# First projections of three feed-forward stages as seven block products, in a four-layer float32 kernel

## What was changed

The first projection of a group is a product of weights (256 x 1024 or, gate and up together, 256 x 2048) with `gT` (256 x 512). Both are cut in two by two blocks, and the result comes from seven block products instead of eight, by Strassen's scheme in Winograd's form. A block of the weights is 128 input features by 512 (layer 3: 1024) hidden features, a block of tokens 256 wide. GpSimd forms four sums of weight blocks (once for each expert, and once for layers 2 and 3), VectorE four sums of token blocks (`mix`) after each modulation. The hidden rows are taken in `M` steps of 256 (2, in layer 3 it is 4), whose products are interleaved. Products add up in PSUM where they can; ScalarE copies intermediate values out, and VectorE adds the rest. The loops over groups are unrolled, and in the first expert's group some routing work moves ahead.

```diff
-                self.tmp = W.take(512)
+                self.mix = [W.take(256) for _ in range(4)]
...
+        def pool_weight_sums(g, Q, n, u):
+            a11, a12, a21, a22 = Q.blocks[u]
+            s2, s3, s4 = Q.extra[u]
+            done = Q.s["f_sum"]
+            nc.gpsimd.tensor_tensor(s3, a11, a21, ALU.subtract).then_inc(done.sem, 1)
+            after(g, done, 4 * n + 1)
+            nc.gpsimd.tensor_tensor(a21, a21, a22, ALU.add).then_inc(done.sem, 1)
+            after(g, done, 4 * n + 2)
+            nc.gpsimd.tensor_tensor(s2, a21, a11, ALU.subtract).then_inc(done.sem, 1)
+            after(g, done, 4 * n + 3)
+            nc.gpsimd.tensor_tensor(s4, a12, s2, ALU.subtract).then_inc(done.sem, 1)
...
-                for j in range(FJ):
...
-                    after(pe, Q.s["f_he"], t * FJ + (j - 3))
-                    for k in range(KC):
-                        ins = nc.tensor.matmul(HB[j % 4], Q.w1[u][:, k, j * P:(j + 1) * P], Q.gT[:, k, :],
-                                               start=(k == 0), stop=(k == KC - 1))
+            def product(bank, w, m, h, first=True):
+                for i in range(2):
+                    at = (2 * m + i) * P
+                    ins = nc.tensor.matmul(bank[:, 256 * i:256 * i + 256], w[:, at:at + P], h,
+                                           start=first and i == 0, stop=i == 1, skip_group_check=True)
+                return ins
...
+                def A(m):
+                    after(pe, *Q.summed(t, "c11", m - 1))
+                    product(BANK_C, a12, m, b21).then_inc(done, 1)
+                def B(m):
+                    after(pe, *(Q.summed(t, "left", m - 2) if Q.kind == "l3" else Q.part(t, "h21", m - 2)))
+                    product(BANK_A[m % 2], a11, m, b11).then_inc(done, 1)
+                def C(m):
+                    after(pe, *Q.summed(t, "c12", m - 2))
+                    product(BANK_D[m % 2], s1, m, t1).then_inc(done, 1)
+                def D_(m):
+                    after(pe, *Q.part(t, "p1", m))
+                    product(BANK_A[m % 2], s2, m, t2, False).then_inc(done, 1)
+                def E(m):
+                    after(pe, *Q.part(t, "u2", m))
+                    product(BANK_A[m % 2], s3, m, t3, False).then_inc(done, 1)
+                def F_(m):
+                    after(pe, *Q.summed(t, "c22", m))
+                    product(BANK_D[m % 2], s4, m, b22, False).then_inc(done, 1)
+                def G(m):
+                    after(pe, *Q.part(t, "u3", m))
+                    product(BANK_A[m % 2], a22, m, t4, False).then_inc(done, 1)
...
+                # experts and layer 2: B0 B1 A0 D0 D1 C0 C1 E0 E1 A1, turn, F0 G0 F1 G1, turn
+                # layer 3: B0 A0 C0 D0 B1 A1 E0 D1 C1 G0 E1 F0 B2 G1 A2 D2 F1 C2 E2 B3 A3 G2 D3 F2 C3 E3, turn, G3 F3
...
+                nc.vector.tensor_tensor(t3, b22, b12, ALU.subtract)
+                ch.link(nc.vector.tensor_tensor(t1, b12, b11, ALU.subtract))
+                ch.link(nc.vector.tensor_tensor(t2, b22, t1, ALU.subtract))
+                nc.vector.tensor_tensor(t4, b21, t2, ALU.subtract).then_inc(Q.s["f_h"].sem, 1)
...
+            def c11(t, m):
+                out = places(t, m)[0]
+                after(v, *Q.product(t, "A", m))
+                after(v, *Q.part(t, "p1", m))
+                nc.vector.tensor_tensor(out, two(BANK_C), out, ALU.add).then_inc(Q.s["f_summed"].sem, 1)
...
+            def first_part(t, m):
+                out = Q.held[m % 2][0] if Q.kind == "l3" else Q.hidden_at(m, 0)
+                after(a, *Q.product(t, "B", m))
...
+                nc.scalar.activation(out, two(BANK_A[m % 2]), ACT.Copy).then_inc(s["f_part"].sem, 1)
...
+            following(g, "l1")
+            weight_sums(0)
             pool_hot(g, 0)
...
             gather(0)
             pool_hot(g, 1)
+            pool_hot(g, 2)
             gather(1)
-            for i in range(2, len(GROUPS)):
-                pool_hot(g, i)
+            pool_hot(g, 3)
             for t in range(NG):
+                if t + 1 < NG:
+                    weight_sums(t + 1)
                 if t + 2 < NG:
                     gather(t + 2)
                 scatter(t)
```

More of the change, by code:

```diff
@@ L1294, in __init__ @@
                     self.w1, self.w2 = fc1, fc2
+                    spare = Region(x.rearrange("p t d -> p (t d)"))
+                    extra = [[spare.take(512) for _ in range(3)] for _ in range(2)]
                 elif kind == "l2":
@@ new lines, in __init__ @@
+                if kind == "l3":
+                    self.blocks = [(l3_gate[:, 0, :], l3_gate[:, 1, :], l3_up[:, 0, :], l3_up[:, 1, :])] * 2
+                else:
+                    self.blocks = [(w[:, 0, 0:512], w[:, 1, 0:512], w[:, 0, 512:F], w[:, 1, 512:F]) for w in self.w1]
+                self.extra = extra
+                self.M = 4 if kind == "l3" else 2
+                self.s = signals("f_xn f_a f_h f_y f_done" + {"moe": "", "l2": " f_yt f_bk", "l3": ""}[kind], NG)
+                if kind == "l3":
+                    self.products = ("B0 A0 C0 D0 B1 A1 E0 D1 C1 G0 E1 F0 B2 G1 A2 D2 F1 C2 E2 B3 A3 G2 D3 F2 C3 E3 G3 F3"
+                                     ).split()
+                    self.sums = ("c11_0 c11_1 c22_0 left_0 c22_1 c12_0 left_1 c11_2 right_0 c12_1 right_1 c22_2 c11_3 "
+                                 "left_2 c12_2 right_2 c22_3 left_3 c12_3 right_3").split()
+                    self.parts = ("p1_0 gl_0 u2_0 p1_1 u3_0 u2_1 gl_1 u3_1 p1_2 gr_0 u2_2 gl_2 gr_1 u3_2 p1_3 gl_3 u2_3 "
+                                  "gr_2 u3_3 gr_3").split()
+                else:
+                    self.products = "B0 B1 A0 D0 D1 C0 C1 E0 E1 A1 F0 G0 F1 G1".split()
+                    self.sums = "c11_0 c22_0 c22_1 c11_1 c12_0 c12_1".split()
+                    self.parts = ("p1_0 p1_1 u2_0 u2_1 h11_0 u3_0 u3_1 h22_0 h22_1 h11_1 h21_0 h12_0 h21_1 h12_1"
+                                  ).split()
@@ L1303, in __init__ @@
+                self.s |= signals("f_product", NG * len(self.products))
+                self.s |= signals("f_summed", NG * len(self.sums))
+                self.s |= signals("f_part", NG * len(self.parts))
+                self.s |= signals("f_sum", 4 * (E8 if kind == "moe" else 1))
                 if kind == "moe":
@@ L1305, in __init__, with counted, product, summed @@
                     self.s |= signals("f_in0 f_in1 f_ga0 f_ga1", NG // 2 * 64)
+            def counted(self, order, t, name, m):
+                if m < 0:
+                    t, m = t - 1, m + self.M
+                return t * len(order) + order.index(f"{name}{m}") + 1 if t >= 0 else 0
+            def product(self, t, name, m):
+                return self.s["f_product"], self.counted(self.products, t, name, m)
+            def summed(self, t, name, m):
+                return self.s["f_summed"], self.counted(self.sums, t, name + "_", m)
@@ L1307, in build_program, with part, hidden_at @@
+            def part(self, t, name, m):
+                return self.s["f_part"], self.counted(self.parts, t, name + "_", m)
+            def hidden_at(self, m, quarter):
+                low, right = quarter // 2, quarter % 2
+                at = 4 * low + 2 * m
+                return self.hid[:, at:at + 2, 256 * right:256 * right + 256]
         LAST = [psS[:, 0:D], psS[:, 512:512 + D], psP[:, 0:D], psP[:, 512:512 + D]]
         def is_last_expert(Q, t):
-            return Q.kind == "moe" and isinstance(t, int) and t == NG - 1
+            return Q.kind == "moe" and t == NG - 1
@@ new lines, in build_program, with two @@
+        BANK_A = [psP[:, 0:512], psP[:, 512:1024]]
+        BANK_D = [psO[:, 0:512], psO[:, 512:1024]]
+        BANK_C = psW1[:, :]
+        def two(ap):
+            return ap.rearrange("p (a b) -> p a b", b=256)
+        def pool_weight_sums(g, Q, n, u):
[9 more added lines that the diff above has]
+            nc.gpsimd.tensor_tensor(s4, a12, s2, ALU.subtract).then_inc(done.sem, 1)
@@ new lines, in pe_ff, with turn, hidden @@
+        def pe_ff(pe, Q):
+            M = Q.M
+            def turn(n, k):
+                if k == 0:
+                    after(pe, Q.s["f_xn"], n + 1)
+                    after(pe, Q.s["f_h"], n)
+                ps = (psW0, psW1)[k]
+                for r in range(4):
+                    ins = nc.tensor.transpose(ps[:, r * P:(r + 1) * P], Q.xn[:, r, k * P:(k + 1) * P], ident)
+                if k == KC - 1:
+                    ins.then_inc(Q.s["f_a"].sem, 1)
+            def product(bank, w, m, h, first=True):
[4 more added lines that the diff above has]
+                return ins
+            def hidden(t, u, ahead):
+                a11, a12, s1, a22 = Q.blocks[u]
+                s2, s3, s4 = Q.extra[u]
+                t1, t2, t3, t4 = Q.mix
+                b11, b21, b22 = Q.gT[:, 0, 0:256], Q.gT[:, 1, 0:256], Q.gT[:, 1, 256:512]
+                s = Q.s
+                done = s["f_product"].sem
+                def A(m):
[19 more added lines that the diff above has]
```

(267 more changed lines are left out.)

84 lines of the change are left out of this document (40 added, 44 removed).

## What the kernel has to compute

```python
# layer 1: 8 experts, each takes the 512 tokens with the largest gate
g = _ln(tok[idx_flat], mlp_g, mlp_b).reshape(k_cap, E, d)
y = jnp.einsum('ked,ehd->keh', g, fc1s) + b1s
y = jax.nn.gelu(y, approximate=True)
y = jnp.einsum('keh,edh->ked', y, fc2s) + b2s
tok = tok.at[idx_flat].add((y * w[..., None]).reshape(-1, d))
...
# layer 2
x = x + g_mlp * (jax.nn.gelu(_modulate(_layernorm(x), sh_mlp, sc_mlp) @ W1 + b1, approximate=False) @ W2 + b2)
...
# layer 3
nx = _ada_rmsnorm(x, time_emb, w_norm2, t2_w1, t2_b1, t2_w2, t2_b2)
gate = jax.nn.gelu(nx @ w_gate, approximate=False)
x = x + gate * (nx @ w_up) @ w_down
```

## Baseline

| What | Value |
|---|---|
| Time, median of 3 runs | 2763.15 us (2759.25 to 2764.06) |
| Span of the profiled execution | 2765.5 us |
| TensorE matmul, busy | 2553.8 us, 92% |
| VectorE, busy | 1544.1 us, 56% |
| ScalarE, busy | 1062.2 us, 38% |
| GpSimd, busy | 439.6 us, 16% |
| TensorE's share of the chain that ended last | 81% |
| Mean granted clock of TensorE, share of full | 0.962 |

### Its profile

One profiled execution on the slowest core, in us unless ns is written; L12 is line 12 of the kernel. 1 busy time (PEld: TensorE's weight loads), 2 busy tenths in 40 slices (PEclk: granted clock), 3 DMA queues, 4 the chain that ended last, 5 costly groups with the idle time before them and its releaser, 6 DMA issues.

```text
span 2765.5 us, 61215 instructions
## 1 busy us (share of the span) xinstructions
PE 2553.8 (92%) x24673; PEld 1796.7 (65%) x24673; DVE 1544.1 (56%) x3588; ACT 1062.2 (38%) x2136; POOL 439.6 (16%) x432
## 2 busy tenths in 40 slices
PE   6997899999999849997999999997998899699999
PEld 5886466666666536675888888884443677456555
DVE  5888678878788573112555555443333599722221
ACT  5885456555565402211323333322111677310110
POOL 2322001011010013422011111010000455300000
PEclk9999899999999959998999999998999999899999
DMA  5000000000000143534000000000000233100000
GB/s 210 3 2 2 20 27 26 23 30 23 23 30 23 42 113 93 142 90 137 1 0 0 0 0 0 0 1 0 0 0 0 77 108 113 51 8 16 8 15 16
DMA packets 72126, 101.97 MB, mean 37 GB/s; under 512 B 10865, under 2 KB 50289, under 8 KB 71473
## 3 DMA queue, kind: packets, MB, share of 16 engines
q1 hardware_dynamic: 65840, 91.46, 10.3%
q0 software_dynamic: 6144, 8.56, 1.6%
HBM read 67.20 MB, written 32.80 MB: 36 GB/s over the span
## 4 chain that ended last, share of the span: by engine, by line
PE 81%; DMA 7%; DVE 6%; issue 2%; ACT 2%; POOL 1%; SPq 1%; DVEq 0%; ACTq 0%; POOLq 0%
PE psW L322 16%; PE psW L315 9%; PE psS L1377 8%; DMA rotated<-work 6%; PE psP L437 4%; PE psP L1343 4%; PE psP L430 4%; PE psP L1337 4%; PE psS L1371 4%; PE psO L1337 4%; PE psO L1343 4%; PE psS L381 3%; PE psO L414 3%; PE psW L529 3%; PE psO L346 2%; PE psP L397 2%
## 5 line engine op out<-in xcount | busy, mean ns | idle before, releaser
L322 PE MATMUL psW<-r,work 128*128 128x512 f32 x1024 | 483.4, 606 | 1.0 <-DVE work L773 1.0
L1270 POOL TENSOR_TENSOR work<-work 128x512 f32<-128x512 f32 x128 | 132.0, 1042 | 1147.1 <-DVE work L807 1147.1
L322 PEld LDWEIGHTS psW<-r,work 128*128 128x128 f32 x1024 | 181.3, 192 | 163.6 <-issue 157.9
L315 PE MATMUL psW<-work,r 128*128 128x128 f32 x2048 | 244.2, 278 | 1.0 <-DVE work L773 1.0
L315 PEld LDWEIGHTS psW<-work,r 128*128 128x128 f32 x2048 | 235.6, 193 | 3.5 <-DVE work L773 1.4
L1377 PE MATMUL psS<-r,work 128*128 128x256 f32 x960 | 211.2, 381 | 5.7 <-DVE work L1450 5.3
L1377 PEld LDWEIGHTS psS<-r,work 128*128 128x128 f32 x960 | 181.2, 190 | 33.2 <-DVE work L1450 6.1
L1184 ACT ACTIVATE work<-work 128x512 f32<-128x512 f32 x128 | 80.1, 626 | 277.2 <-DVE work L786 277.2
L1534 ACT ACTIVATE work<-psP 128x512 f32<-128x512 f32 x64 | 38.2, 597 | 285.9 <-PE psO L1337 285.9
L529 PE MATMUL psW<-work,r 128*128 128x128 f32 x1024 | 135.0, 286 | 7.3 <-ACT work L1084 6.5
L1450 DVE TENSOR_TENSOR work<-work,psO 128x512 f32<-128x512 f32 x64 | 44.0, 688 | 168.0 <-ACT work L1534 168.0
(11 more groups left out here) (284 smaller groups left out, 4652.3 us busy)
## 6 DMA issues: line engine op xcount, KB each, us to landing
r<-in_l_fc SPq DMA_DIRECT2D x16, 1024.0 KB
rotated<-work SPq DMA_DIRECT2D x60, 256.0 KB
work<-mod_rows SPq DMA_DIRECT2D x64, 128.0 KB, 2.8
work<-rotated SPq DMA_DIRECT2D x30, 256.0 KB
r<-in_l_w SPq DMA_DIRECT2D x2, 3072.0 KB, 14.4
x<-in_x SPq DMA_DIRECT2D x8, 512.0 KB, 9.7
gather_table<-work SPq DMA_DIRECT2D x32, 128.0 KB, 1.8
moe_sum<-work SPq DMA_DIRECT2D x32, 128.0 KB, 1.7
```

The lines of the kernel that those rows point to most:

```text
L315: ins = nc.tensor.matmul(ps[:, q * P:(q + 1) * P], w[:, k, lo + q * P:lo + (q + 1) * P], L.hT[:, k, :], start=(k == 0), stop=(k == KC - 1))
L322: ins = nc.tensor.matmul(ps[:, 0:width], L.hT[:, k, :], w[:, k, lo:lo + width], start=(k == 0), stop=(k == KC - 1))
L1270: nc.gpsimd.tensor_tensor(E, E, halves(L.rs)[i].unsqueeze(2).broadcast_to([P, 8, N]), ALU.mult).then_inc(L.s[f"prob{i}"].sem, 1)
```

## A guess before measuring

The prediction took TensorE to bound the kernel where the change acts. Savings of 45 us in the groups less 7 us of losses gave 38 us, so 2725 us, with a range of 2713 to 2746 us.

## Measured

New time over old: 0.9846, so faster.

The changed kernel takes 2718.41 us, the median of 4 runs (2715.86 to 2719.12), against 2761.43 us before (4 runs, 2759.25 to 2764.06). The ratio is 0.9846, 95% interval 0.9831 to 0.9861: 43 us, or 1.5%, faster. The run that was profiled took 2719.1 us, with a span of 2716.9 us.

The account below looks back on a forecast made before the run.

Parts of the forecast that it names:

- TensorE bounds the groups, so fewer columns are less time: Expert and gated stages: TensorE's matmuls follow without a gap; an eighth of the first projections' columns goes, at half width.
- The work added to VectorE and ScalarE hides behind TensorE: Each quarter of a gated group: VectorE gets 3.4 us and ScalarE 3.0 us, against TensorE's 6.2 us.
- 45 us saved in the groups: First projections: 13.7 to 12.3 us in 16 expert or plain groups, 27.5 to 24.6 us in 8 gated: 22 + 23.
- the 0.22 us taken for a record of 256 columns: Price of each half-width product instruction, from the second projection's 14.08 us for 64 instructions, against half of 0.43 us.
- 7 us lost at the stages' starts: Token mixes hide under a second projection except at each stage's start, 5 us in all; first expert's reordered routing about 2 us.
- The strongest way to a slower kernel: GpSimd's weight sums make each of eight experts wait 6 us, copies alternating with GELU force ScalarE reloads: about 2775 us; slower 0.06.

## Looking back

### Why the prediction was right, and which of its terms were not

The cause of the 43 us is the eighth of TensorE's columns that the seven products save. With the eighth product put back alone, and all copies, sums and written-out loops left as they are, the kernel took 2775.73 us instead of 2718.41 us, and the period of each group grew by the repeated records' full time (1.73 us for an expert, 3.46 us for a gated group). Writing out the loops of the kernel before, alone, gave a ratio of 1.0001 (0.999 to 1.0012).

- **TensorE bounds the groups, so fewer columns are less time.** Right. Inside the groups of the changed kernel TensorE's rows follow each other without a gap, apart from one wait at the edge of each stage: 0.40 us in the first expert's group, 0.55 us in layer 2's last group and 0.69 us in the last gated group.
- **The work added to VectorE and ScalarE hides behind TensorE.** Right inside the groups: 199 us more of VectorE and 129 us more of ScalarE show no other wait there. The order of products puts two or three others between a product and the one that needs its copy. Part of VectorE's 199 us is itself waiting: at the later experts single token sums took up to 1.49 us instead of 0.42 us while GpSimd made weight sums, but under a second projection, where TensorE does not wait for them.
- **45 us saved in the groups.** Too small. The seven periods between second projections alone saved 13.5 us (experts), 13.0 us (layer 2) and 28.2 us (gated), and with about one more period's saving in each first group (an estimate from these periods: 1.9, 1.9 and 4.0 us) it is some 62 us. The step that failed first is the 0.22 us taken for a record of 256 columns: it divided the 14.08 us of a run of 64 records, which hold the tail of the last one. From the start of such a run to the start of the next matmul it is 13.82 us in the changed kernel (1196.52 to 1210.34 us), 0.216 us each, and the products ran at 0.216 us too. Over the 1792 product records of the 24 groups that is some 7 us. The Trainium skill, TensorE: Matmul & The Clock Gate, section "Wait — 56ns, not 53.3ns?", has a fixed cost of about 2.5 ns for each matmul at the full clock. The trace agrees: at a granted clock of 1.00, two records of 256 columns take 2 x 0.2158 us, some 2 ns more than the 0.4294 us of one record of 512, so halving the width was nearly free. The other part that was not counted is a wait that vanished: in a gated group 1.57 us passed from the start of the transposes to the second projection, 0.54 us of it a wait for VectorE, and now the transposes take 0.87 us and nothing waits behind them. That is 0.7 us in each of eight groups, some 6 us. The remaining 4 us or so of the difference were not taken apart.
- **7 us lost at the stages' starts: 5 us for the token sums, 2 us for the reordered routing.** Too small, by about 13 us. A start is the stretch from the last matmuls before a stage (for the experts, the slot transposes) to its first second projection. The starts of the experts and of layer 2 grew by 6.4 and 7.8 us and that of the gated stage shrank by 1.6 us, although each holds a shorter first group; with that group's saving added the losses are 8.3, 9.7 and 2.5 us, some 20 us. The token sums by themselves cost what was forecast, four times 0.42 us at each start. What was missed is that GpSimd's sums hold up VectorE's short operations, on which everything waits at a start: 0.18 us operations took up to 2.38 us, and 0.42 us ones up to 4.61 us. With the gated stage's weight sums moved under a second projection, layer 2's start was 7.1 us shorter; with GpSimd's work held until the first expert's token sums are made, the first expert's start was 5.8 us shorter; each alone took 6.4 us off the median. The interval of each overlaps that of the changed kernel, so the two stretches in the traces carry the finding; 7.1 and 5.8 us add up to the missing 13 us, though the two moves were not tried together. The reordered routing, priced at 2 us, shows no cost: once GpSimd's work is held back, the first expert's start has 0.9 us left over beside the token sums, and the other two stages 0.7 to 0.8 us.
- **The strongest way to a slower kernel** was that GpSimd's weight sums, ahead of its gathers, make each of the eight experts wait 6 us, and that ScalarE reloads tables between copies and GELU. It saw GpSimd as the risk, but in the wrong place: its sums delay no expert after the first (period 26.78 us, no gap), and ScalarE loads no table inside the groups (eight loads in the whole execution, as before).

So the forecast of 2725 us against 2718 us measured hides two errors that partly cancel: some 17 us more was gained in the groups, and some 13 us more lost at the starts. That it came so close is partly luck.

The Trainium skill, SBUF — State Buffer, section "Who interferes with whom", gives a rule for such collisions: a VectorE operation with two SBUF inputs, or in a mode that uses both ports, and a GpSimd operation that reads SBUF exclude each other for a whole instruction, and whoever comes second waits; a VectorE operation with at most one SBUF input, outside those modes, is free. The traces agree for the most part: the held operations of 32 elements end with the GpSimd operation (within 0.05 us) and those of 256 elements 0.3 us after it, with GpSimd second it was GpSimd's product that took 5.80 us, and a sum from a PSUM bank and SBUF beside it kept its 0.69 us. One record does not fit: the first expert's second token sum lasted 4.61 us, through two GpSimd operations, although its recorded start lies 0.34 us before the first of them.

### What to carry to other kernels

Where matmuls follow each other without a gap, an eighth fewer columns was nearly an eighth less time even in block products of half the width (12.1 us instead of 13.7 us for an expert's first projection), with an order that leaves two or three products between a product and the one that needs its copy; no other order was tried. Take the pitch of a stream of instructions from start to start, not from the length of a run of them. Work given to GpSimd because it is idle can hold up each of VectorE's SBUF operations for a whole GpSimd instruction, here 0.18 us operations for up to 2.38 us: put it under a stretch in which VectorE is idle or reads PSUM, or in which nothing waits for VectorE, and not beside the short dependent chain at the start of a stage.

### What the runs showed of the hardware beyond what was expected

A VectorE operation of 32 elements (0.18 us alone) took up to 2.38 us beside a GpSimd sum of 2.34 us, and the profile books the wait as busy time of VectorE. So an engine's busy time can grow without more work: a chain of a dozen such operations at layer 2's start cost 7.1 us of the stage. The same collision with GpSimd second stretched a GpSimd product from 2.76 to 5.80 us. TensorE's mean granted clock did not move with the change (0.962 before, 0.961 after), although its weight loads went from 65% to 71% of the span.
